# Batch seven's output product and norm moved among the last unit's scores, and two key pieces computed after the first maxima

### Which function is being tuned?

```python
q_ = (q @ Wq + bq).reshape(b, lq, N_HEAD, qh)
k_ = (k @ Wk + bk).reshape(b, lv, N_HEAD, qh)
v_ = (v @ Wv + bv).reshape(b, lv, N_HEAD, vh)
scores = jnp.einsum('bqhd,bkhd->bhqk', q_, k_) / np.sqrt(qh).astype(jnp.float32)
attn = jax.nn.softmax(scores, axis=-1)
out = jnp.einsum('bhqk,bkhd->bqhd', attn, v_).reshape(b, lq, V_DIM)
out = out @ Wo + bo
x = resid + out
mu = jnp.mean(x, axis=-1, keepdims=True)
var = jnp.mean(jnp.square(x - mu), axis=-1, keepdims=True)
return (x - mu) / jnp.sqrt(var + LN_EPS) * ln_g + ln_b
```

### Which lines change?

At the start two instead of three key pieces (fk) are made ahead of the first maxima; each of the other two comes behind four maxima, so 68 instead of 64 maxima stand ahead of the first tile. The n and y items of batch seven (index `BATCHES - 2`) are no longer among the gaps; they stand behind `times_v(s - 1)` in every second wide tile from `wide_from + 2` on, in a PSUM bank that the wide scores don't use, each waiting for the item before it. The store of unit 0's shift rows is issued before the wait for the stored values.

```diff
--- before.py
+++ after.py
@@ -88,9 +88,9 @@
 
 
 SOON, MAXIMA_SOON, MAXIMA_LATER = 2 * KPIECES, 2, 4
-FIRST_KEYS = KPIECES - 1
+FIRST_KEYS = 2
 WARM_UP = 48
-WARM_BEHIND = {("pq", 0, HALVES - 1): 12, ("fk", 0, 0): 4, ("fk", 0, 1): 4, ("fk", 0, 2): 12}
+WARM_BEHIND = {("pq", 0, HALVES - 1): 12, ("fk", 0, 0): 4, ("fk", 0, 1): 12}
 
 
 
@@ -130,8 +130,9 @@
         later = ([("pk", 0, 0, j) for j in range(KPIECES)] + [("gk", 0, j) for j in range(KPIECES)]
                  + [("pv", 0, j) for j in range(VPIECES)] + [("pk", 0, 1, j) for j in range(KPIECES)])
         start = len(self.items)
-        self.take_maxima(QTILES)
-        self.add([("fk", 0, FIRST_KEYS)])
+        for j in range(FIRST_KEYS, KPIECES):
+            self.take_maxima(QTILES)
+            self.add([("fk", 0, j)])
         for n, it in enumerate(later):
             self.take_maxima(MAXIMA_SOON if n < SOON else MAXIMA_LATER)
             self.add([it])
@@ -147,7 +148,10 @@
                                                                    for k in range(len(GAPS[n])))]) + 2
         self.last_items = [max(n for n in range(len(self.items)) if (self.items[n][0] in BY_ACT) == by_act)
                            for by_act in (False, True)]
-        assert self.taken == len(maxima) and not self.owed
+
+        self.late = self.add([of_batch(it, BATCHES - 2) for _, it in ENDING if it[0] != "o"])
+        self.late_at = {self.wide_from + 2 + 2 * k: n for k, n in enumerate(self.late)}
+        assert self.taken == len(maxima) and not self.owed and max(self.late_at) < TILES - 1
 
         self.at = {it: n for n, it in enumerate(self.items)}
 
@@ -165,6 +169,10 @@
         self.banks, self.waits = [], []
         last = [None] * RING
         for n, it in enumerate(self.items):
+            if n in self.late:
+                self.banks.append(RING)
+                self.waits.append(n - 1 if n > self.late[0] else None)
+                continue
             bank = min(range(RING), key=lambda i: -1 if last[i] is None else last[i])
             before = last[bank]
             self.banks.append(bank)
@@ -196,7 +204,8 @@
         b, at = divmod(s, IN_BATCH)
         items = []
         if b:
-            items += [of_batch(it, b - 1) for tile, it in ENDING if tile in (at, at + 1)]
+            items += [of_batch(it, b - 1) for tile, it in ENDING
+                      if tile in (at, at + 1) and (b < BATCHES - 1 or it[0] == "o")]
         if b < BATCHES - 1:
             late = LATE_QUERIES - PROJECT[0][0] if b == 0 else 0
             items += [of_batch(it, b + 1) for tile, it in PROJECT
@@ -279,7 +288,7 @@
 
         psum = stack.enter_context(nc.psum_tensor("psum", [P, 8, BANK], F32))
         s_bank = [psum[:, n, :] for n in range(SBANKS)]
-        ring = [psum[:, SBANKS + n, :] for n in range(RING)]
+        ring = [psum[:, SBANKS + n, :] for n in range(RING)] + [s_bank[2]]
         wide_banks = [psum[:, n:n + 2, :] for n in (SBANKS, SBANKS + 2, 0)]
         o_bank = psum[:, SBANKS + RING, :]
 
@@ -479,9 +488,9 @@
             load_kq(0, 1)
             sp.wait_ge(act_took, took(plan.at["pv", 0, VPIECES - 1]))
             store_v(0)
+            place_shift(0)
             sp.wait_ge(v_written, 16)
             load_v(0, 0)
-            place_shift(0)
             load_v(0, 1)
             sp.wait_ge(k_written[1], 16 * KQ_STORES)
             sp.wait_ge(keys_ones[2], 1)
@@ -786,7 +795,6 @@
             ctx_high(2)
             take_first(plan.at["fk", 0, 1])
             ctx_high(3)
-            take_first(plan.at["fk", 0, 2])
             act.wait_ge(wv_loaded, 16)
             act.activation(wparts[HI][:, 2, :, :], w_in[:, 2], ACT.Copy).then_inc(weights_hi, 1)
             for n in plan.ahead:
@@ -850,6 +858,8 @@
                 exps_of_pair(s, 0)
                 exps_of_pair(s, 1)
                 copy_out(s - 1)
+                if s in plan.late_at and plan.items[plan.late_at[s]][0] in BY_ACT:
+                    take(plan.late_at[s])
             copy_out(TILES - 1)
             for t in range(QTILES):
                 act.wait_ge(last_back, t + 1)
@@ -1246,6 +1256,8 @@
                 scores_of_pair(s, 0)
                 scores_of_pair(s, 1)
                 times_v(s - 1)
+                if s in plan.late_at:
+                    item(plan.late_at[s])
             times_v(TILES - 1)
 
             pe.wait_ge(resid_ready, QTILES * BATCHES)
```

### What did one profiled run look like?

How to read it: one execution, slowest core, us unless ns; L and a number is a source line. 1 busy time by engine, 2 the same in 40 slices (tenths; PEclk the granted TensorE clock), 3 DMA queues, 4 the chain that set the end, 5 groups by cost and what they waited for, 6 DMA issues and landing times.

```text
span 1284.6 us, 22857 instructions
## 1 busy us (share of the span) xinstructions
PE 1253.4 (98%) x8636; PEld 598.3 (47%) x8636; DVE 1087.4 (85%) x1972; ACT 982.5 (76%) x1894; POOL 418.0 (33%) x351
## 2 busy tenths in 40 slices
PE   8999999999999999999999999999999999999987
PEld 7644544444444454444544454444544445444323
DVE  6799789898889878998789978889788987899942
ACT  5367788777887778877787777877788777887885
POOL 5652205442072510816026340543307251021301
PEclk9999999999999999999999999999999999999999
DMA  6667273825645264732739237373463617362100
GB/s 182 199 157 175 56 159 96 150 101 101 153 93 126 86 131 123 142 87 86 144 106 185 86 78 159 95 150 102 96 158 79 124 34 136 118 133 37 35 1 17
DMA packets 49334, 143.67 MB, mean 112 GB/s; under 512 B 13604, under 2 KB 16164, under 8 KB 49220
## 3 DMA queue, kind: packets, MB, share of 16 engines
q1 hardware_dynamic: 34248, 101.94, 35.4%
q0 software_dynamic: 14832, 40.27, 12.5%
q10 hardware_dynamic: 144, 0.00, 0.0%
HBM read 87.84 MB, written 53.35 MB: 110 GB/s over the span
## 4 chain that ended last, share of the span: by engine, by line
PE 88%; DVE 6%; ACT 4%; issue 2%; POOL 0%; DVEq 0%; POOLq 0%; ACTq 0%
PE psum L1198 29%; PE psum L1164 27%; PE psum L1070 9%; PE psum L1125 7%; PE psum L1102 6%; DVE mx L919 5%; PE psum L1077 2%; PE psum L1145 2%; PE psum L1091 2%; ACT probs L808 2%; ACT probs L817 2%; PE psum L1132 1%; PE psum L1207 1%; PE psum L1115 1%; PE psum L1082 1%
## 5 line engine op out<-in xcount | busy, mean ns | idle before, releaser
L919 DVE TENSOR_REDUCE mx<-psum 128x1 f32<-128x512 f32 x1536 | 970.3, 683 | 123.6 <-PE psum L1070 123.2
L808 ACT ACTIVATE probs<-psum 128x512 f32<-128x512 f32 (+1 forms) x1592 | 838.0, 600 | 192.0 <-PE psum L1164 190.1
L1164 PE MATMUL psum<-qrys,keys 50*128 50x512 f32 (+1 forms) x1592 | 548.7, 437 | 6.6 <-ACT probs L808 5.8
L1070 PE MATMUL psum<-keys,qrys 48*128 48x512 f32 x1536 | 528.2, 437 | 5.1 <-DVE negT L952 1.5
L1164 PEld LDWEIGHTS psum<-qrys,keys 50*128 50x128 f32 (+1 forms) x1592 | 253.2, 181 | 413.8 <-ACT probs L808 377.3
L1198 PE MATMUL psum<-probs,vals 128*17 128x512 f32 (+1 forms) x3328 | 437.9, 598 | 3.5 <-ACT probs L817 1.0
L1070 PEld LDWEIGHTS psum<-keys,qrys 48*128 48x128 f32 x1536 | 241.9, 185 | 24.2 <-DVE mx L919 8.0
L586 POOL TENSOR_TENSOR high<-whole,zero 128x1604 fp32r<-128x1604 f32 (+1 forms) x21 | 53.2, 2535 | 480.4 <-ACT whole L758 450.7
L1198 PEld LDWEIGHTS psum<-probs,vals 128*17 128x17 f32 (+1 forms) x3328 | 55.1, 95 | 135.8 <-issue 107.2
L615 POOL TENSOR_TENSOR rstd<-mv,eps 128x1 f32<-128x1 f32 x32 | 6.5, 203 | 286.6 <-DVE mv L970 215.5
L1102 PE MATMUL psum<-ctxT,wparts 128*128 128x402 f32 (+1 forms) x384 | 87.5, 363 | 3.9 <-DVE negT L952 3.7
(11 more groups left out here) (104 smaller groups left out, 633.6 us busy)
## 6 DMA issues: line engine op xcount, KB each, us to landing
keys<-kparts SPq DMA_DIRECT2D x62, 401.0 KB, 9.1
vunits<-v_stage SPq DMA_DIRECT2D x8, 1768.0 KB, 6.0
vals<-vunits SPq DMA_DIRECT2D x32, 442.0 KB, 4.9
keys<-kparts SPq DMA_DIRECT2D x62, 200.5 KB, 8.0
kparts<-high POOLq DMA_DIRECT2D x15, 802.0 KB, 8.2
kparts<-whole POOLq DMA_DIRECT2D x15, 802.0 KB, 10.2
ctx_in<-in_ctxT SPq DMA_DIRECT2D x7, 1604.0 KB, 6.7
qrys<-qparts SPq DMA_DIRECT2D x62, 128.0 KB, 9.1
```

What stands on the lines that cost most here:

```text
L808: act.activation(probs[0:rows, s % PBUFS, h * BANK:(h + 1) * BANK], s_bank[n % SBANKS][0:rows, :], ACT.Exp, scale=SCALE).then_inc(probs_re ...
L919: dve.tensor_reduce(mx[u % 2][:, i, p, t, c:c + 1], bank, AX.X, ALU.max).then_inc(dve_took, 1)
L1070: mm = pe.matmul(bank, qrys[g][rows, p, t * P:(t + 1) * P], keys[g][rows, p, c * BANK:(c + 1) * BANK], start=True, stop=True)
L1164: pe.matmul(s_bank[n % SBANKS][0:w, :], keys[g][rows, p, kt * P:kt * P + w], qrys[g][rows, p, :], start=True, stop=True).then_inc(scores_r ...
```

### What were the times without the change?

| | |
|---|---|
| median of 3 runs | 1287.74 us (1287.55 to 1293.14) |
| profiled execution | 1286.38 us, span 1284.6 us |
| TensorE matmul busy | 1253.4 us (98%) |
| VectorE busy | 1087.4 us (85%) |
| ScalarE busy | 982.5 us (76%) |
| GpSimd busy | 418.0 us (33%) |
| busy from 1180 to 1200 us, of 20 us | TensorE 19.47, VectorE 20.00, ScalarE 16.79, GpSimd 11.26 |
| busy from 1240 to 1260 us, of 20 us | TensorE 18.20, VectorE 0.00, ScalarE 20.00, GpSimd 0.00 |
| batch seven's y items on VectorE (L947, L965, L970, L975), from 1165 to 1205 us | 1.6 + 1.7 + 0.7 + 1.6 = 5.6 us busy |
| batch seven's n items on ScalarE (L777) | two copies, 625 ns each |

### Did it help?

New time over old: 1.0287, so slower.

The changed kernel takes 1326.05 us (1323.74 to 1328.52) against 1287.78 us: a ratio of 1.0287, 95% interval 1.0253 to 1.0322. It is 2.9% slower: the medians lie 38.3 us apart, and the spans of the profiled executions 38.1 us (1322.7 us against 1284.6 us).

The account below looks back on a forecast made before the run. VectorE's maxima set the pace up to the last wide tiles, ScalarE's exponentials in them; the residual delays the tail by 6.8 us and its slower clock adds 2.4 us, about +9 us: 1296 us, 8 in 10 between 1290.5 and 1300.5.

Parts of the forecast that it names:

- The direction: Whole kernel: slower at a chance of 0.70, within half a per cent 0.23, faster 0.07.
- the residual: Before TensorE's tail: last product, 1.1 us on VectorE, then 19.7 us until batch seven's y is free; tail +6.8 us.
- the start: Before the first tile: third key piece queues behind four maxima, +1.2 us, but four maxima more are done early.
- The order of the key pieces itself: At the start: the third key piece now queues behind four maxima, put at +1.2 us.
- VectorE's gift: VectorE's last stretch loses four maxima (2.5 us) and batch seven's sums and norm (about 4.5 us); wide tiles start 5.8 us earlier.
- The products in the wide tiles: Wide tiles: some 0.3 us per product delaying the next scores; with two 0.62 us ScalarE copies, about 2.1 us longer.
- The tail's clock: TensorE's tail after nearly 10 us of idleness: transposes at 0.156 against 0.109 us each, slower by some 2.4 us.

### Why was the prediction wrong?

**The direction and the residual were right; the forecast was +8 us and the measured loss is 38 us.** It comes of two causes that nearly add up: against the kernel before, run beside each, the first alone costs 23.1 us and the second alone 17.5 us by the medians. The larger one was not seen: 68 instead of 64 maxima stand ahead of the first tile, and with that alone, everything else as before, the kernel took 1312.6 us (1.0164 times the kernel before). The other is the residual: with only batch seven's products and norm moved to the wide tiles it took 1306.83 us (1.014), and with these items one to a tile instead of one to every second tile 1288.89 us (1.0007).

**The step that failed: the start.** The prediction said that four maxima more "are done early", a shift of work that costs 1.2 us at the start and gives 2.5 us back at the end. It priced maxima as work and did not ask whether what they read is there. By unit 27 the changed kernel was 22.7 us late. TensorE takes its items in one order, so a maximum that stands four places earlier and whose keys have not landed stops the items and scores behind it too. The first pair of unit 0 has 26 items. Before, 24 stood ahead of the first value piece; now 28 do, so that the second pair's first maxima stand ahead of it and wait for GpSimd, which makes their low parts until 47.4 us. Four maxima are also about one half of a pair of tiles, 2.5 us, by which every later unit asks sooner for its loads. Two windows, before and then after (us, busy us with counts of TensorE, its weight loads, VectorE, ScalarE, GpSimd; granted clock, DMA share, GB/s):

```profile
40.00:50.00 10.00, 8.86 (x57) 6.42 (x57) 7.24 (x13) 3.03 (x8) 7.38 (x6) 1.00 0.49 138
...
490.00:500.00 10.00, 10.00 (x72) 5.00 (x72) 8.30 (x14) 8.35 (x17) 0.00 (x0) 1.00 0.56 204
```

```profile
40.00:50.00 10.00, 6.17 (x34) 4.95 (x34) 4.66 (x9) 2.79 (x6) 8.99 (x8) 0.89 0.44 156
...
490.00:500.00 10.00, 7.55 (x43) 3.08 (x41) 4.32 (x10) 4.16 (x10) 0.00 (x0) 0.83 1.04 160
```

Around each wait TensorE is idle and the granted clock falls: to 0.89 and 0.83 in these windows, where it was 1.00 before, and to 0.50, the 1.2 GHz level, from 496 to 498 us. Ahead of the second of these stretches the queue had begun to issue the loads for the next batch's first two units at 480.67 us, and the maxima that need the first of them went on only at 493.72 us. With the new order of the key pieces but two maxima instead of four ahead of the first two value pieces, so that 64 stand ahead again, and with batch seven's items left in the gaps, the kernel took 1293.19 us, ratio 1.0021 (0.9998 to 1.0043); with 68 ahead it took 1313.82 us. The order of the key pieces itself, priced at 1.2 us, is therefore worth 0 to 5 us and was not the error.

That the four maxima are the cause is shown; how their price divides is not. With the four taken behind the last item ahead of the tiles, where nothing waits for GpSimd, the kernel still took 1305.2 us (1.0122), so the first wait is only a part of it.

**VectorE's gift: right in sign, and half of it reached the wide tiles.** Forecast were 2.5 us for four maxima and 4.5 us for batch seven's sums and norm, 7.0 us together. The last maximum and the first wide exponential, before and then after:

```profile
1231.99 0.68 DVE mx L922 x2
...
1235.27 1.72 ACT probs L817 x2
```

```profile
1248.77 0.68 DVE mx L932 x2
...
1254.11 1.71 ACT probs L825 x2
```

The changed kernel is 22.7 us late at unit 27, 16.8 us at its last maximum and 18.8 us at its first wide exponential. So 5.9 us came back on VectorE, but only 3.8 us by the start of the wide tiles: the maxima now end four places earlier against the narrow tiles, and more scores and products stand behind the last one, 4.7 us instead of 2.6 us. How the 3.8 us divide was not settled: with only the late items moved 1.9 us reached the wide tiles (9.4 us late at unit 27, 7.6 us at the first wide exponential), and with only the start changed none did (25.9 us late, then 28.6 us).

**The products in the wide tiles: too cheap.** The prediction gave each product 0.3 us. From one to the next the chain takes 4.65 us (1277.24 to 1281.89), where two tiles without one take 3.66 us, from the exponential at 1257.63 us in the kernel before to this one:

```profile
1261.29 0.20 ACT probs L817
```

So each product costs 0.99 us: it holds TensorE for 1.07 us, and the next scores and then ScalarE wait nearly all of that. From their first exponential to the copy of unit 31 the wide tiles grew by 5.2 us, 4 us of it for the four products; from that exponential to the end of the last product they took 28.9 us (1254.11 to 1282.96) where 26.3 us were forecast.

**The residual: right, and nearly in size.** Forecast were 20.8 us from the last product to the last residual sum and nearly 10 us of wait; measured are 22.1 us (1282.96 to 1305.02) and 11.3 us. The missing 1.3 us are roots: three of four stand behind the last product (from 1283.91 us on), where one did before, since VectorE's order puts each variance behind the sums of the next tiles.

**The tail's clock: right in direction, and near in size by luck.** Forecast were 2.4 us; the six and sixteen matmuls behind the wait took 2.93 and 3.18 us instead of 1.49 and 1.75 us, 2.9 us more. The granted clock is 0.50, the 1.2 GHz level, from 1305 to 1308 us, where it was 1.00 in the tail before. With the wait down to 0.4 us, in the kernel with one item to a wide tile, they took 1.56 and 1.75 us. The Trainium skill, in "Advanced Engine Details and Errata" under "Clock Domains", states that on trn2 TensorE's array clock is gated to 1.2 GHz when idle. These rows agree: the six matmuls took twice as long behind 11.3 us of idleness. The rows from which the 2.4 us were taken do not show this: where the first 48 transposes ran, from 0 to 10 us, the granted clock is 1.00, and 0.156 against 0.109 us makes 1.4 us of the 3.24 us of these matmuls.

In the profiled executions the misses of these five steps, 21.5, 3.2, 2.5, 1.3 and 0.5 us, make up the 29 us between the sum of the forecast's terms, about +9 us, and the 38.1 us measured; the start is three quarters of it.

### What carries over to other kernels?

In an engine that takes its items in order, moving work earlier is a change of its deadline as well as of its place: for each item that moves, look up what it reads and when that lands, and compare it with the time at which the item will now be asked for. Work that was slack keeps being slack only while its last reader is far off; when a producer is moved towards the end, count the whole chain behind it (here norm, store, load, four sums: 22 us) up to the wait that it releases. A schedule with no wait in its trace may still be one tile away from several.

### What did the runs show of the hardware?

A low granted clock can also come without a long wait. In the profiled execution of the kernel in which only batch seven's products and norm were moved, whose program equals the one before in this stretch, the windows from 60 to 90 us are (columns as above):

```profile
60.00:70.00 10.00, 9.59 (x35) 5.99 (x33) 6.34 (x14) 2.43 (x5) 1.15 (x2) 0.61 0.59 226
70.00:80.00 10.00, 9.29 (x25) 6.16 (x26) 5.78 (x11) 3.12 (x7) 2.83 (x3) 0.54 0.17 49
80.00:90.00 10.00, 10.00 (x48) 5.23 (x47) 7.28 (x13) 5.47 (x12) 9.61 (x5) 0.63 0.69 158
```

TensorE is busy for 93% and more of the time at little over half its clock, where the granted clock of the kernel before was 1.00, and no wait of it there is above 1.0 us. This execution reached the end of unit 0 some 9.3 us later than the kernel before did. From there to unit 27 the two keep their distance within 0.1 us, so all of this difference arose in the start; what lowers the clock there was not tried.
